# Half sums and half differences of keys in the second layer's attention, value products in two column parts, mask tiles loaded earlier

**Profiler page.** How to read it: one execution, slowest core, us unless ns; L and a number is a source line. 1 busy time by engine, 2 the same in 40 slices (tenths; PEclk the granted TensorE clock), 3 DMA queues, 4 the chain that set the end, 5 groups by cost and what they waited for, 6 DMA issues and landing times. The chain is left out here.

```text
span 3573.2 us, 51682 instructions
## 1 busy us (share of the span) xinstructions
PE 2981.4 (83%) x18320; PEld 1203.9 (34%) x18320; DVE 2616.7 (73%) x6042; ACT 2150.4 (60%) x2740; POOL 451.6 (13%) x633
## 2 busy tenths in 40 slices
PE   5999997896999999985799998967469988889836
PEld 2333333443122222223355555545322222222214
DVE  6999973666999999946566666640868888888821
ACT  2566673323377777773355555522369999899822
POOL 2000001333000000000000000014220011102023
PEclk7899998997799999997899999978779999999968
DMA  4443202343211111000000000011362222221102
GB/s 146 58 106 62 33 13 48 64 80 112 30 27 27 22 22 22 12 3 3 31 1 1 1 7 7 1 54 50 106 140 33 33 33 39 27 30 23 53 24 74
DMA packets 172975, 148.27 MB, mean 41 GB/s; under 512 B 79672, under 2 KB 130632, under 8 KB 172720
## 3 DMA queue, kind: packets, MB, share of 16 engines
q1 hardware_dynamic: 168624, 137.21, 19.2%
q0 software_dynamic: 4096, 7.78, 0.7%
HBM read 95.13 MB, written 49.68 MB: 41 GB/s over the span
## 5 line engine op out<-in xcount | busy, mean ns | idle before, releaser
L1321 ACT ACTIVATE a_probs<-a_scores 128x1024 f32<-128x1024 f32 (+3 forms) x896 | 791.5, 932 | 374.1 <-PE a_scores L1203 233.9
L1344 DVE TENSOR_REDUCE a_part_max<-a_slot_ps 128x1 f32<-128x512 f32 x1280 | 798.6, 684 | 30.9 <-PE a_slot_ps L1181 29.6
L2341 DVE TENSOR_TENSOR a_probs<-a_logit_ps,a_gate 128x1024 f32<-128x1024 f32 x512 | 602.4, 1219 | 98.8 <-ACT a_gate L2200 97.5
L1181 PE MATMUL a_slot_ps<-a_k_op,a_q_op 48*128 48x512 bf16 (+3 forms) x1792 | 579.1, 380 | 95.6 <-DMA a_mask_wide<-in_mask_wide 17.9
L2205 ACT ACTIVATE a_probs<-a_probs 128x2048 f32<-128x2048 f32 x256 | 488.1, 1907 | 7.7 <-DVE a_probs L2341 7.6
L1203 PE MATMUL a_scores<-a_q_op,a_k_op 51*128 51x512 bf16 (+3 forms) x1792 | 452.4, 361 | 7.1 <-ACT a_probs L1321 6.1
L1223 PE MATMUL a_o_ps<-a_probs,a_v_op 128*32 128x512 f32 (+3 forms) x3584 | 437.9, 561 | 1.2 <-ACT a_o_sb L1308 0.6
L1181 PEld LDWEIGHTS a_slot_ps<-a_k_op,a_q_op 48*128 48x128 bf16 x1792 | 150.2, 94 | 697.5 <-DVE a_part_max L1344 469.2
L2106 PE MATMUL a_logit_ps<-space 96*128 96x512 bf16 x1024 | 303.3, 387 | 71.2 <-DVE a_probs L2341 62.4
L2200 ACT ACTIVATE a_gate<-a_diff_ps 128x1024 f32<-128x1024 f32 x256 | 261.6, 1022 | 55.2 <-PE a_diff_ps L2106 47.5
L2119 PE MATMUL a_o_ps<-a_probs,a_v_op 128*32 128x512 f32 x2048 | 274.0, 607 | 7.0 <-DVE a_o_sb L2334 3.1
(11 more groups left out here) (400 smaller groups left out, 3758.3 us busy)
## 6 DMA issues: line engine op xcount, KB each, us to landing
e_coef<-coef_dram SPq DMA_DIRECT2D x16, 1024.0 KB, 9.9
a_q_op<-scratch_q SPq DMA_DIRECT2D x384, 32.0 KB
a_k_op<-scratch_k SPq DMA_DIRECT2D x384, 32.0 KB
scratch_q<-p_parts SPq DMA_DIRECT2D x24, 384.0 KB, 3.4
scratch_k<-p_parts SPq DMA_DIRECT2D x24, 384.0 KB, 3.4
space<-scratch_k SPq DMA_DIRECT2D x192, 32.0 KB
space<-scratch_g SPq DMA_DIRECT2D x192, 32.0 KB
space<-scratch_q SPq DMA_DIRECT2D x192, 32.0 KB
```

The costliest lines, as they stand in the source:

```text
L1181: nc.tensor.matmul(out[:, 0:width], q_op[g][r0:r0 + MAX_ROW, e, qt * P:(qt + 1) * P], k_op[g][r0:r0 + MAX_ROW, e, kh * CH:kh * CH + width] ...
L1321: nc.scalar.activation(probs[gs % NB][:, 2 * e:2 * e + 2, off:CH], scores[e][:, :, off:CH], ACT.Exp, scale=scale).then_inc(probs_done, 1)
L1344: nc.vector.tensor_reduce(part_max[u % 2][:, kh, col:col + 1], slot[:, 0:w], axis=AX.X, op=ALU.max).then_inc(slot_done, 1)
L2341: nc.vector.tensor_tensor(probs[gs % 4][:, m, :, :], logit_ps[m][:], gate[gs % 2][:], op) \
```

**Starting point.**

| what | before |
|---|---|
| time, median of 3 runs (range) | 3595.76 us (3593.62 to 3598.79) |
| time of the profiled execution | 3575.11 us |
| its span | 3573.2 us |
| busy over the span: PE, DVE, ACT | 83%, 73%, 60% |
| granted TensorE clock over the span | 0.924 |

**Computes.**

```python
# first layer: causal; second layer: all keys, bias on q, k, v
q, k, v = split(x_n @ W_qkv + b_qkv)              # 16 heads x 8 features
scores = einsum('bhqd,bhkd->bhqk', q, k) * SCALE
scores = scores - max(scores, axis=-1)
attn = exp(scores)
attn = attn / maximum(sum(attn, axis=-1), 1e-12)
ctx = einsum('bhqk,bhkd->bhqd', attn, v)
```

**Modification.** In the second layer's attention, let a and b be the keys at the same place of the first and of the second half of a sequence. The larger of q.a and q.b is q.(a+b)/2 + |q.(a-b)/2|. For one slot pair in four (odd row tiles of odd heads) TensorE now multiplies the queries by half differences and by half sums. ScalarE takes the absolute value of the first slot into SBUF (128 x 512), and VectorE adds it to the second slot and takes the maximum in one `tensor_tensor_reduce`. A unit has 8 such pairs among its 64 slots. The projection makes the half sums and differences with two accumulated matmuls for each sequence (one more item for every second chunk, 20 items instead of 16), from halved weights that GpSimd prepares; they go through DRAM, with six more loads for each unit.

In both narrow attentions the value matmuls of a step are issued in two parts by columns, the first part in the next step, after its second pair of scores, the second part one step later, after the first pair of scores. The three mask tiles of the first attention are loaded during the first projection.

```diff
 # NarrowShape
+    EIGHT = ((0, 0, 0), (1, 0, 0), (0, 0, 1), (1, 1, 0), (0, 1, 0), (1, 0, 1), (0, 1, 1), (1, 1, 1))
...
+            self.slots = [(2 * e + jj, qt + odd, kh) for e in range(2) for qt in range(0, KB, 2) for jj, odd, kh in self.EIGHT]
...
+        j, qt, kh = self.slots[s]
+        return not self.causal and j % 2 == 1 and qt % 2 == 1      # in_pair
...
+        return self.in_pair(s) and self.slots[s][2] == 0            # apart
...
 # NarrowOperands.load_early and load_qk
+        if self.causal and c == 3:
+            for n, tile in (("ident2", self.ident2), ("mask_b2", self.mask_b2), ("mask_wide", self.mask_wide)):
+                sp.dma_start(tile[:], self.consts[n]).then_inc(self.masks_loaded, 16)
...
+            if self.halves is not None:
+                src = self.halves[b, kp].rearrange("(g x r) t -> g r x t", g=GROUPS, r=8)
+                r0 = HALF_ROWS + n * 8
+                sp.dma_start(self.k_halves[g][r0:r0 + 8, :, :, :].rearrange("r i e t -> r (i e) t"), src[g]).then_inc(self.qk_loaded[g], 16)
...
 # TensorE
-                                 k_op[g][r0:r0 + MAX_ROW, e, kh * CH:kh * CH + width], start=True, stop=True).then_inc(slot_ready, 1)
+                keys = k_op[g][r0:r0 + MAX_ROW, e, kh * CH:kh * CH + width]
+                if shape.in_pair(s):
+                    keys = operands.k_halves[g][r0:r0 + MAX_ROW, 1 - kh, e, :]
...
+                middle = (off + CH) // 2
+                first, last = ((off, middle), (middle, CH))[part]
...
                 for j in range(H):
-                    mm = nc.tensor.matmul(o_ps[32 * j:32 * (j + 1), off:CH], v_op[g][:, kb, 32 * j:32 * (j + 1)],
-                                          probs[(u * S + n) % NB][:, j, off:CH], start=kb == 0, stop=n in shape.half_end)
+                    mm = nc.tensor.matmul(o_ps[32 * j:32 * (j + 1), first:last], v_op[g][:, kb, 32 * j:32 * (j + 1)],
+                                          probs[gs % NB][:, j, first:last], start=kb == 0 and part == 0,
+                                          stop=n in shape.half_end and part == 1)
...
+                        if e == 1 and gs > 0:
+                            values(gs - 1, 0)
                         for v, s in todo[cut[2 * e + 1]:cut[2 * e + 2]]:
                             a_slot(v, s)
-                    if n > 0:
-                        values(u, n - 1)
-                    elif u > 0:
-                        values(u - 1, S - 1)
+                        if e == 0 and gs > 1:
+                            values(gs - 2, 1)
...
 # ScalarE
+                    if apart:
+                        act.wait_ge(slot_ready, n + 1)
+                        if count > 2:
+                            act.wait_ge(slot_done, shape.released[shape.place["slot", *pairs[count - 3]]][1])
+                        nc.scalar.activation(sizes[(count - 1) % 2][:], slot_ps[n % BANKS][:], ACT.Abs).then_inc(size_done, 1)
...
 # VectorE
+                if shape.in_pair(s):
+                    count = pairs.index((u, s)) + 1
+                    dve.wait_ge(size_done, count)
+                    nc.vector.tensor_tensor_reduce(out=slot[:], in0=slot[:], in1=sizes[(count - 1) % 2][:], scale=1.0,
+                                                   scalar=-3e38, op0=ALU.add, op1=ALU.max,
+                                                   accum_out=part_max[u % 2][:, kh, col:col + 1]).then_inc(slot_done, 1)
+                    return
```

More of the change, by code:

```diff
@@ L114, in apply_norm, with project @@
     return ins
-def project(nc, name, src, mv, rstd, wq, wk, wv, qs, ks, vs, ident, load_early, gain=None, qk_bias=None, v_bias=None, fresh=None):
-    NB, ITEMS = 4, 2
+def project(nc, name, src, mv, rstd, wq, wk, wv, qs, ks, vs, ident, load_early, gain=None, qk_bias=None, v_bias=None, fresh=None, halves=None,
+            half_bias=None):
+    NB = 4
+    items = [(c, kind) for c in range(CHUNKS) for kind in ("qkh" if halves is not None and c % 2 else "qk")]
+    of_chunk = [[n for n, (c, _) in enumerate(items) if c == chunk] for chunk in range(CHUNKS)]
     groups = ((0,), (1,), (2, 3), (4, 5), (6, 7))
@@ L131, in sem @@
             return nc.alloc_semaphore(f"{name}_{n}")
-        w_qk = [sb(f"w_qk{i}", [P, P]) for i in range(ITEMS)]
+        w_qk = [sb(f"w_qk{i}", [P, P]) for i in range(2)]
+        w_half = [sb(f"w_half{i}", [P, P]) for i in range(2)]
         w_v = sb("w_v", [P, P])
@@ L150, in project @@
         v_stored = [sem(f"v_stored{i}") for i in range(4)]
-        n_loads = 3 + sum(a is not None for a in (gain, qk_bias, v_bias))
+        n_loads = 3 + sum(a is not None for a in (gain, qk_bias, v_bias, half_bias))
         block = ctx.enter_context(nc.Block())
@@ L165, in _ @@
                 b, half = c // 2, c % 2
-                for i in range(ITEMS):
-                    n = c * ITEMS + i
+                for n in of_chunk[c]:
+                    kind = items[n][1]
+                    if kind in "qk":
+                        dram = (qs if kind == "q" else ks)[b, :, :, half * CH:(half + 1) * CH]
+                    else:
+                        dram = halves[b]
                     sp.wait_ge(lo_done, n + 1)
-                    sp.dma_start((qs, ks)[i][b, :, :, half * CH:(half + 1) * CH].rearrange("k f t -> f k t"),
-                                 parts[n % (2 * NB)][:]).then_inc(stored[n % (2 * NB)], 16)
+                    sp.dma_start(dram.rearrange("k f t -> f k t"), parts[n % (2 * NB)][:]).then_inc(stored[n % (2 * NB)], 16)
                 sp.wait_ge(v_done, c + 1)
@@ L174, in _ @@
                 if c == 3:
-                    for i in range(4):
-                        sp.wait_ge(stored[i], 16)
+                    for n in of_chunk[0] + of_chunk[1]:
+                        sp.wait_ge(stored[n], 16)
                 if c >= 3:
@@ L181, in _ @@
             for i in range(2 * NB):
-                sp.wait_ge(stored[i], 16 * (CHUNKS * ITEMS // (2 * NB)))
+                sp.wait_ge(stored[i], 16 * len(range(i, len(items), 2 * NB)))
             for i in range(4):
@@ L361, in _ @@
             for c in range(CHUNKS):
[L362 to L363 removed]
+                for n in of_chunk[c]:
+                    remainder(n)
                 values_out(c)
@@ L1059, in __init__ @@
         self.v_loaded = [nc.alloc_semaphore(f"{name}_v_loaded{i}") for i in range(GROUPS)]
-        self.qs, self.ks, self.vs = qs, ks, vs
+        self.qs, self.ks, self.vs, self.halves = qs, ks, vs, halves
+        self.loads = 4 * len(PAIR_PARTS)
+        if halves is not None:
+            self.k_halves = [sb(f"k_halves{i}", [P, 2, 2, CH], BF16) for i in range(GROUPS)]
+            self.loads += len(PAIR_PARTS)
+        self.causal, self.consts = shape.causal, consts
+        self.ident2, self.mask_b2 = (sb(n, [P, 2, P], BF16) for n in ("ident2", "mask_b2"))
+        self.mask_wide = sb("mask_wide", [P, CH])
+        self.masks_loaded = nc.alloc_semaphore(f"{name}_masks_loaded")
     def load_qk(self, sp, u, parts=range(len(PAIR_PARTS))):
@@ L1120, in narrow_attention @@
         block = ctx.enter_context(nc.Block())
-        N_QK, N_MAX = 4 * len(PAIR_PARTS), 6
+        N_QK, N_MAX = operands.loads, 6
+        pairs = [key[1:] for key in shape.place if key[0] == "slot" and shape.in_pair(key[2]) and not shape.apart(key[2])]
         def column_of(j, qt):
@@ L1267, in _ @@
                         max_turn(u + 1)
-            values(UNITS - 1, S - 1)
+            values(UNITS * S - 2, 1)
+            for part in range(2):
+                values(UNITS * S - 1, part)
             o_turn(UNITS - 1, 1)
@@ L1308, in copy_out, with slot_sizes @@
                 nc.scalar.activation(o_sb[hq][:], o_ps[:], ACT.Copy).then_inc(o_copied, 1)
+            def slot_sizes(todo):
+                for u, s in todo:
+                    n = shape.place["slot", u, s]
+                    apart, count = shape.released[n]
+                    if apart:
[3 more added lines that the diff above has]
+                        nc.scalar.activation(sizes[(count - 1) % 2][:], slot_ps[n % BANKS][:], ACT.Abs).then_inc(size_done, 1)
+            slot_sizes([(0, s) for s in range(NA)])
+            slot_sizes([(1, s) for s in shape.head_start()])
             for u in range(UNITS):
@@ L1312, in _ @@
                     off, gs = shape.off(hq, kb), u * S + n
+                    todo = shape.ahead(u, n)
+                    cut = [len(todo) * p // 4 for p in range(5)]
                     if n == 1 and u > 0:
@@ L1326, in _ @@
         def _(dve):
+            for i in range(2):
+                nc.vector.memset(part_max[i][:], -3e38).then_inc(preset, 1)
+            dve.wait_ge(preset, 2)
             if shape.causal:
-                for i in range(2):
-                    nc.vector.memset(part_max[i][:, 1, :], -3e38).then_inc(preset, 1)
-                dve.wait_ge(preset, 2)
                 dve.wait_ge(masks_loaded, 48)
```

113 lines of the change are left out of this document (73 added, 40 removed).

**Forecast.** The prediction took VectorE to bound the second layer's attention, with VectorE, ScalarE and TensorE close together after the change. Its terms, -50 + 5 - 3 - 4 = -52 us, gave 3544 us, range 3515 to 3582.

**After the run.** The kernel now needs 1.1% more time.

| | before | after |
|---|---|---|
| time, median of 4 runs (range) | 3594.69 us (3592.12 to 3598.79) | 3628.77 us (3623.76 to 3653.57) |
| ratio to before, 95% interval | | 1.0106 (1.0066 to 1.0146) |
| busy over the span: PE, DVE, ACT | 83%, 73%, 60% | 84%, 71%, 62% |
| matmul instructions | 18320 | 21920 |
| last score product of the second layer at | 1592.2 us | 1624.2 us |

What follows compares the result with a forecast made beforehand.

Steps and rivals of the forecast that it cites:

- slower rival: Both attentions: TensorE the hidden limit, doubled value instructions 0.1 us in each of 448 steps, ScalarE returns VectorE's gain; 3616 us, chance 0.07.
- VectorE sets the pace, so 0.59 us less work in 5.24 gives some 0.39: Second layer's attention: eight slots fall from 5.24 to about 4.85 us; 128 such eights x 0.39 = 50 us less.
- Value products in halves hold up the scores less: Second layer's attention: value products in halves of some 0.5 us delay scores less, which ScalarE needs on time; no separate size.
- In the first layer finer values let slots through sooner, 4 us less: First layer's attention, no engine full: earlier slots against twice the value matmuls; 4 us less, uncertain by 12.
- About 5 us at the layer's start: Second layer's start: four more projection items and six more loads a unit give back about 5 us.
- About 3 us less from the early masks: First attention's start: TensorE's first slot comes 3.6 us late because of the mask load; about 3 us less.

**Why the prediction was wrong.**

The prediction was 3544 us, 52 us faster; the kernel came out 34 us slower, at 3628.77 us, beyond its slower rival of 3616 too.

**The main cause.** VectorE was not the limit that its 99% busy time made it seem. Two others were, and the change cleared neither. With value products undivided, a ring of waits sets 2.49 us a step in the second layer: the fourth slot of a step waits for the bank of the first, which is issued behind the value block (1.00 us), and the next value block stands behind the fourth slot. VectorE's four maxima need 2.39 us of it, and no idle time is shown for the rest, so the ring did not show. Half sums spared VectorE 0.6 us in eight slots, and it stood idle for 0.60 us. With half sums and undivided values the kernel took 3601.15 us, level with before (ratio 1.0009). Issuing the value products in two places fills TensorE, so that the eight middle steps of a unit stay as long as they were (19.4 us), and delays the copy of the output at the start of each half of the queries, whose first two steps grow from 9.8 to 11.5 us a unit. It costs 27 us (3601.15 to 3628.77), of which the traces show 6.4 us at the end of the first layer and 20.8 us in the second attention (704.3 to 725.1 us). What remains of the loss against before is the dearer start of the second layer, less what the early masks and the first unit gained: in the traces +10.8 us between the first attention and the first slot of the second, and -2.5 and -3.4 us.

**"VectorE sets the pace, so 0.59 us less work in 5.24 gives some 0.39."** This step failed. The sizes of the new instructions were right: the add-and-maximum is 0.70 us long, the absolute value 0.60, and VectorE's busy time fell by 63 us in a 500 us window. But a full engine was taken for the limit, and the spacing of its maxima for their cost: 474.4/764 = 0.62 us is what the ring allowed, and with the value block cut to half its columns and no half sums the same maxima came every 0.60 us and a step took 2.39 us instead of 2.49. When, with half sums and undivided values, the value block was cut to half its columns and nothing else changed, eight slots in the middle of a unit fell from 4.97 to 4.47 us and the kernel from 3601.15 to 3550.64 us; then half sums were worth 32 us of attention time, against 3 us with the full block. The Trainium skill, Perfetto Trace Analysis, section Identifying the Most-Contended Engine, has the engine with the highest occupancy optimized first. In the second attention of before that was VectorE (493.43 of 500 us), and with its work cut and the values left whole the kernel stayed at a ratio of 1.0009, so this case differs from the rule, and the measurement decides.

**"Value products in halves hold up the scores less."** This failed by its sign. Two blocks of half the columns hold TensorE 1.14 us, one whole block 1.00, and each block costs about 0.1 us more at the change from bf16 products. The number of instructions was not it: both parts together at the end of a step cost 3 us over undivided ones, and hold TensorE the same 1.00 us. Spread over the step they cost 27. With the same spread and each block cut to a quarter of the columns, the second attention fell from 725.1 to 678.9 us, so the blocks' time on TensorE holds the kernel. The rival had named a hidden limit of TensorE, priced by the number of instructions at 0.1 us a step or 45 us, and set 25 us of gain by half sums against it. It was right in part: the loss came by TensorE, but from the places and at 27 us, and half sums gave 3 us of attention time, not 25. Its other half, ScalarE in its fixed order handing the gain back, did not show: with that order unchanged the shorter block gave 50 us.

**"In the first layer finer values let slots through sooner, 4 us less."** Wrong by its sign, inside the stated 12 us: from first score to last mask product the first attention took 445.2 us before, 445.7 with undivided values and early masks, 450.5 after.

**"About 5 us at the layer's start."** The right term, sized too small: from the first item of the projection to the first slot 39.0 us before, 47.4 after, and 40.6 without half sums. So their items and loads cost about 7 us of it.

**"About 3 us less from the early masks."** This held in size for one kernel and in part for the one predicted: the first score came at 103.9 us with undivided values and early masks, 106.9 before. In after it came at 105.5, 1.4 us earlier than before.

What stays open is part of the 20.8 us that divided values cost in the second attention. The last 13 of its 16 units take 12 us longer than with undivided values: 22 us at the first two steps of each half, where the copy waits (19.8 us of ScalarE's idle time in 500), less 9 us in the next two steps and nothing in the middle. The first three units take 8 us longer. The longer stretch at half clock, which the section on the hardware gives, falls into them, but no run shows its share alone.

**What to carry to other kernels.**

An engine busy for 99% of a stage does not prove that relieving it helps, and the spacing of its instructions is not yet their cost: one in four that comes late, 0.68 us behind the last instead of 0.60, is a wait though no idle time is shown. Before taking work off it, add up the ring that runs through the fixed order of issue, the number of buffers and the longest block in that order; where the ring is as long as the engine's work or longer, as 2.49 against 2.39 us here, the engine's relief turns into idle time. A long block that is divided over two places to open such a ring costs the filling engine more than its length, 0.14 us and two changes a step here, and moves back what waits for its end, here the copy of the output. Both have to be set against what the other engines can really take up. The cheap test is to shorten the block without changing the order, and see which kernel moves.

**What the runs showed of the hardware.**

The granted TensorE clock stays at 0.50, its level of 1.2 GHz, for long at the start of the second attention, though TensorE is nearly always busy. Busy time by window, before:

```profile
885.00:940.00 55.00, 52.80 (x101) 9.09 (x98) 54.05 (x92) 3.69 (x4) 5.56 (x13) 0.50 0.21 32
940.00:1000.00 60.00, 57.45 (x378) 11.96 (x376) 58.40 (x100) 45.21 (x49) 1.95 (x5) 0.98 0.28 38
```

and after:

```profile
900.00:960.00 60.00, 55.85 (x150) 10.98 (x153) 54.19 (x101) 15.30 (x21) 5.21 (x13) 0.50 0.32 43
960.00:1000.00 40.00, 39.32 (x341) 9.76 (x333) 31.84 (x61) 31.25 (x37) 1.95 (x5) 0.90 0.31 29
```

TensorE is busy 52.80 of 55 us at half clock in before and 55.85 of 60 in after, and the clock rises only after that. Until the first exponential (936.8 us in before, 948.5 in after) TensorE's work was almost slots alone. By ten-microsecond windows it rose at about 942 us in before, 58 us after the first slot, and at about 968 us in after, 69 us after it; in the kernel with quarter-width parts it was the window from 980 to 990 us, over 80 us after. A slot product is 604 ns long on average from 890 to 940 us in before, at 0.50, and 384 ns from 1000 to 1500 us, at 1.00. What held the clock down was not tried.

Two products in different halves of the array's rows can start at the same time (a slot and a pair of scores both at 1206.90 us in the timeline of after, the pair 0.60 us long). A block of three such products reaches the next values after 0.53 us (1206.90 to 1207.43), one of five after 0.76 us (1208.00 to 1208.76), so the time grows less than their number.
